# Two banks for the transposed scores and two for the attention's sums, in place of three and one

**Profile.** One profiled execution on the slowest core, in us unless ns is written; L12 is line 12 of the kernel. 1 busy time (PEld: TensorE's weight loads), 2 busy tenths in 40 slices (PEclk: granted clock), 3 DMA queues, 4 the chain that ended last, 5 costly groups with the idle time before them and its releaser, 6 DMA issues. The chain is left out here.

```text
span 2346.5 us, 43530 instructions
## 1 busy us (share of the span) xinstructions
PE 2101.2 (90%) x12268; PEld 1468.3 (63%) x12268; DVE 1719.8 (73%) x4995; ACT 1368.0 (58%) x3316; POOL 1307.6 (56%) x1478
## 2 busy tenths in 40 slices
PE   4898999999899899899989989983399999999698
PEld 2554665555555556466555555642399999999687
DVE  3676687678678668668767767836488888888498
ACT  1265555555565555555555556563288887788454
POOL 2355464754764666556475477454577777777000
PEclk7798998999999899899989999995699999999899
DMA  6556555546565555745555656515122222222575
GB/s 176 125 130 147 109 113 149 125 108 150 124 145 127 131 107 115 169 100 126 146 120 117 149 124 142 115 41 212 26 74 75 74 74 76 74 74 69 180 242 169
DMA packets 190406, 284.46 MB, mean 121 GB/s; under 512 B 54072, under 2 KB 111056, under 8 KB 190032
## 3 DMA queue, kind: packets, MB, share of 16 engines
q1 hardware_dynamic: 168608, 236.43, 42.6%
q0 software_dynamic: 17152, 35.81, 5.0%
q10 hardware_dynamic: 4416, 9.44, 1.1%
HBM read 100.03 MB, written 37.90 MB: 59 GB/s over the span
## 5 line engine op out<-in xcount | busy, mean ns | idle before, releaser
L544 ACT ACTIVATE probs<-scores_T 128x512 f32<-128x512 f32 (+3 forms) x1536 | 654.6, 492 | 246.0 <-PE scores_T L433 234.6
L783 POOL TENSOR_SCALAR_AFFINE_SELECT probs<-probs 128x256 f32<-128x256 f32 x512 | 205.4, 409 | 527.4 <-ACT probs L544 524.4
L492 PE MATMUL ring<-k_stack,q_stack_b 96*128 96x512 f32 (+3 forms) x1024 | 398.0, 431 | 21.6 <-DVE neg_part L691 9.8
L691 DVE TENSOR_REDUCE neg_part<-ring 128x1 f32<-128x512 f32 x512 | 333.6, 685 | 97.5 <-PE ring L492 94.5
L433 PE MATMUL scores_T<-q_stack_b,k_stack 98*128 98x512 f32 (+3 forms) x1024 | 320.7, 389 | 43.9 <-ACT probs L544 42.7
L450 PE MATMUL o_ps<-probs,v_ones 128*17 128x512 f32 (+3 forms) x3072 | 344.4, 522 | 1.7 <-POOL probs L783 1.5
L492 PEld LDWEIGHTS ring<-k_stack,q_stack_b 96*128 96x128 f32 x1024 | 193.5, 198 | 227.8 <-issue 72.8
L696 DVE CUSTOM_DVE_ANT_0 ring<-ring,mask 128x384 f32<-128x384 f32 (+3 forms) x512 | 243.7, 508 | 118.6 <-PE ring L492 116.5
L696 DVE CUSTOM_DVE_ANT_0 ring<-ring,mask,neg_part 128x384 f32<-128x384 f32 (+3 forms) x512 | 260.7, 555 | 66.2 <-PE ring L492 65.8
L1107 ACT ACTIVATE o_sb<-ht_ps,ln_b,ln_g 128x128 f32<-128x128 f32 x544 | 217.8, 450 | 84.7 <-PE ht_ps L1056 82.7
L433 PEld LDWEIGHTS scores_T<-q_stack_b,k_stack 98*128 98x128 f32 x1024 | 188.7, 201 | 98.8 <-ACT probs L544 76.8
(11 more groups left out here) (190 smaller groups left out, 4608.2 us busy)
## 6 DMA issues: line engine op xcount, KB each, us to landing
u_rot<-u SPq DMA_DIRECT2D x128, 256.0 KB
k_stack<-u_rot SPq DMA_DIRECT2D x128, 256.0 KB
lat_w<-lat_split SPq DMA_DIRECT2D x32, 512.0 KB
q_stack_a<-u_rot SPq DMA_DIRECT2D x64, 256.0 KB
q_stack_b<-u_rot SPq DMA_DIRECT2D x64, 256.0 KB
k_stack<-u SPq DMA_DIRECT2D x64, 256.0 KB
y<-y_rows SPq DMA_DIRECT2D x32, 512.0 KB, 6.6
x_raw<-in_xT SPq DMA_DIRECT2D x16, 512.0 KB, 6.1
```

Source lines behind the costliest of these rows:

```text
L492: nc.tensor.matmul(out[:, 0:k1 - k0], q_stack[qb // 4][0:3 * L, row_buf(n, qb // 4), h, P * (qb % 4):P * (qb % 4) + P], k_stack[0:3 * L, n ...
L544: nc.scalar.activation(probs[:, s % 2, h, cols], sc[(t + j) % 3][:, HALF - w:HALF], ACT.Exp).then_inc(exp_done, 1)
L691: nc.vector.tensor_reduce(neg_part[:, n % 2, part_col], src[:], AX_X, ALU.max, negate=True).then_inc(max_taken, 1)
L783: nc.gpsimd.affine_select(both, both, [[0, 2], [1, P]], ALU.is_ge, zero, base=0, channel_multiplier=-1).then_inc(kept, 1)
```

**Timings so far.**

- median of 3 executions: 2370.16 us (2356.79 to 2371.25)
- the profiled execution: 2348.22 us, span 2346.5 us
- TensorE busy: 2101.2 us (90%), weight loads 1468.3 us (63%)
- VectorE busy: 1719.8 us (73%)
- ScalarE busy: 1368.0 us (58%)
- GpSimd busy: 1307.6 us (56%)
- 800 to 1200 us, busy: TensorE 374.89, VectorE 284.44, ScalarE 226.07, GpSimd 233.03 us
- granted TensorE clock in that stretch: 0.93

**Reference program.**

```python
q_for_k = q_lat @ wqk_w.T + wqk_b                       # 32 latents per head
att = jnp.einsum('bhql,bhkl->bhqk', q_for_k, k_lat) * L ** (-0.5)
att = jnp.where(causal[None, None], att, -jnp.inf)
att = jax.nn.softmax(att, axis=-1)
y_lat = jnp.einsum('bhqk,bhkl->bhql', att, v_lat)       # then projections, residual, layernorm
x = _layernorm(x + _L0_attn_ref(x, ...), axis=-1)
x = _layernorm(x + _L0_ffn_ref(x, ...), axis=-1)        # 8 experts, top 2
```

**Patch.**

`scores_T` has two banks in place of three, and a score block waits for the exponential two blocks before it. `o_ps` has two, one for each half of the queries; a half's first product waits for the copy of the same half of the unit before. One more buffer is cleared at the start, and the waits for the constants count one more.

```diff
-        sc = [attention.enter_context(nc.psum_tensor(f"scores_T{i}", [P, HALF], F32)) for i in range(3)]
-        o_ps = attention.enter_context(nc.psum_tensor("o_ps", [P, HALF], F32))
+        sc = [attention.enter_context(nc.psum_tensor(f"scores_T{i}", [P, HALF], F32)) for i in range(2)]
+        o_ps = [attention.enter_context(nc.psum_tensor(f"o_ps{c}", [P, HALF], F32)) for c in range(2)]
...
                     for j, (kb, q0, w, cols) in enumerate(blocks):
-                        if t + j >= 3:
-                            pe.wait_ge(exp_done, t + j - 2)
-                        nc.tensor.matmul(sc[(t + j) % 3][:, HALF - w:HALF], k_stack[:, n % 2, h, P * kb:P * kb + P],
+                        if t + j >= 2:
+                            pe.wait_ge(exp_done, t + j - 1)
+                        nc.tensor.matmul(sc[(t + j) % 2][:, HALF - w:HALF], k_stack[:, n % 2, h, P * kb:P * kb + P],
...
-                    if s in (0, 2) and j == 0 and 2 * n + c:
-                        pe.wait_ge(o_moved, 2 * n + c)
+                    if s in (0, 2) and j == 0 and n:
+                        pe.wait_ge(o_moved, 2 * n + c - 1)
                     for h in range(HG):
-                        last = nc.tensor.matmul(o_ps[32 * h:32 * h + VW, q0 - HALF * c:HALF],
+                        last = nc.tensor.matmul(o_ps[c][32 * h:32 * h + VW, q0 - HALF * c:HALF],
...
-                        nc.scalar.activation(probs[:, s % 2, h, cols], sc[(t + j) % 3][:, HALF - w:HALF],
+                        nc.scalar.activation(probs[:, s % 2, h, cols], sc[(t + j) % 2][:, HALF - w:HALF],
                                              ACT.Exp).then_inc(exp_done, 1)
...
-                    nc.scalar.activation(o_sb[:, HALF * c:HALF * c + HALF], o_ps[:], ACT.Identity).then_inc(o_moved, 1)
+                    nc.scalar.activation(o_sb[:, HALF * c:HALF * c + HALF], o_ps[c][:], ACT.Identity).then_inc(o_moved, 1)
```

More of the change, by code:

```diff
@@ L427, in tensor_items @@
                         if n == 0:
-                            pe.wait_ge(consts_set, 3)
+                            pe.wait_ge(consts_set, 4)
                     c, blocks = step_blocks(s)
                     for j, (kb, q0, w, cols) in enumerate(blocks):
-                        if t + j >= 3:
-                            pe.wait_ge(exp_done, t + j - 2)
-                        nc.tensor.matmul(sc[(t + j) % 3][:, HALF - w:HALF], k_stack[:, n % 2, h, P * kb:P * kb + P],
+                        if t + j >= 2:
+                            pe.wait_ge(exp_done, t + j - 1)
+                        nc.tensor.matmul(sc[(t + j) % 2][:, HALF - w:HALF], k_stack[:, n % 2, h, P * kb:P * kb + P],
                                          q_stack[c][:, row_buf(n, c), h, q0 - HALF * c:q0 - HALF * c + w],
@@ L576, in scalar_items @@
                     if n == 0 and c == 0:
-                        act.wait_ge(consts_set, 3)
-                    nc.scalar.activation(o_sb[:, HALF * c:HALF * c + HALF], o_ps[:], ACT.Identity).then_inc(o_moved, 1)
+                        act.wait_ge(consts_set, 4)
+                    nc.scalar.activation(o_sb[:, HALF * c:HALF * c + HALF], o_ps[c][:], ACT.Identity).then_inc(o_moved, 1)
                 elif kind == "V":
@@ L828, in _ @@
                 nc.vector.memset(v_ones[:], 1.0).then_inc(consts_set, 1)
-                nc.vector.memset(o_ps[:], 0.0).then_inc(consts_set, 1)
+                for c in range(2):
+                    nc.vector.memset(o_ps[c][:], 0.0).then_inc(consts_set, 1)
                 nc.vector.memset(chosen[:], 0.0).then_inc(chosen_set, 1)
@@ L837, in _ @@
                 nc.gpsimd.memset(k_stack[3 * L:3 * L + 2, :, :, :].bitcast(F32), 1.0).then_inc(consts_set, 1)
-                pool.wait_ge(consts_set, 3)
+                pool.wait_ge(consts_set, 4)
                 gpsimd_items(pool, main, pool.to_reg(0.0))
```

**Estimate beforehand.** TensorE was taken to set the pace of the attention: about 58 us lost over 32 units, about a third taken back, so +40 us, and 0 to 5 us gained from the sums bank: 2408 us, range 2374 to 2450.

**After the run.** Change in run time: +1.4%.

The changed kernel took 2401.52 us (median of 10, 2394.58 to 2412.49), the one before 2371.26 us (median of 10, 2356.79 to 2377.65): a ratio of 1.0139, interval 1.0115 to 1.0163. It is 30 us slower.

A forecast was written before the change was run, and what follows sets the result against it.

The forecast's parts named there:

- the wait: Score matmuls in the attention: each block waits one exponential longer, 0.49 us each; in dense stretches this delays TensorE.
- The second sums bank is worth nothing: Products into `o_ps`: TensorE was never seen waiting for a copy of the sums, so gain only 0 to 5 us.
- The loss in one unit: Dense stretch of one unit, 1031 to 1046 us: about six of eleven heads lose 0.15 to 0.4 us, some 1.8 us.
- The multiplication by 32 units: Whole attention: the one unit's loss of some 1.8 us, taken over 32 units, gives about 58 us.
- The waits for exponentials should double: TensorE ahead of the score matmuls: its 42.7 us of waiting for exponentials should about double.
- Waits that exist take some back: Where TensorE waits for VectorE or an operand anyway: about a third of 58 us taken back, leaving +40 us.

**Why the prediction was right in its size and wrong in where the loss lies.**

The forecast was 2408 us, 38 us over a median of 2370 us; measured were 2401.52 us against 2371.26 us, 30 us more (ratio over all executions 1.0139).

**The main cause is the wait.** With two banks for the transposed scores, a head's second block may start only when the exponential of the second block before it, the one that used the same bank, has ended; with three banks it waited for one exponential less. TensorE sets the pace of the attention, so this adds to the time. With three banks left in place and only the wait made that tight, the kernel took 2401.45 us, 35 us over its own runs of the kernel before (2366.55 us; ratio 1.0170); with the two-bank wait ahead of the second block alone it took 2398.93 us, 32 us over (1.0154). In the traces every other pair of score matmuls in the dense stretch that was looked at is held up; a pair that took 0.63 us takes up to 0.99. In the kernel before, 374 of the 1536 score blocks had started ahead of the end of the exponential that the tighter wait is for; in the changed one none does, and 354 start within 0.1 us after it.

**The second sums bank is worth nothing: right as far as can be seen.** The argument was that no copy of the sums stands among what the contraction waited for. With two score banks and a single sums bank the kernel took 2395.96 us, ratio 1.0155, the same loss within the intervals (1.0116 to 1.0193 against 1.0115 to 1.0163). A gain of some microseconds would hide in them; there is no sign of one in the waits.

**The loss in one unit: right.** 1.8 us had been worked out from the timeline of one unit's dense stretch, the part of it from 1031 to 1046 us in which the score pairs follow each other closely (from the start of the tenth of its 24 pairs to that of the twenty-first); the same stretch grew by 1.83 us. Five of the eleven pairs lose 0.1 to 0.5 us each, where six with 0.15 to 0.4 had been expected.

**The multiplication by 32 units: wrong.** That step took one unit as a pattern for all and its dense stretch as the only one, 58 us before deductions. Over the first 31 units (in the last one the clocks differ between traces) this stretch grew by 29.6 us in the changed kernel's trace beside a second trace of the kernel before, and by 40.7 us beside the first: 1.0 and 1.3 us a unit, not 1.8. As time of the kernel it counts for less: with the tight wait in the dense stretch alone the loss is 15 us (2381.72 against 2366.55 us), where 40 were forecast. And in all other pairs alone it is 8 us (2372.68 against 2364.81 us; ratio 1.0048), where the forecast had none: the first steps of a unit have a dense stretch too.

Units come in four kinds, by the head group, since the products for the values and the projections fall at other places in each. Between the changed kernel and the second trace of before, the sum of the medians over the eight units of a kind is 0.2, -0.1, 1.2 and 1.1 us from the tenth pair on in the four kinds, and 0.4, 0.6, 0.2 and 0.0 us in the nine pairs ahead of it: eight times their sum, 3.6 us, is about 29 us. Beside the first trace of before the part from the tenth pair on has 0.3, 0.9, 0.8 and 0.9 us, so the split between the kinds is rough. The unit that was read is of the fourth kind. In the part that was read, the seven units of this kind ahead of the last each grew by 1.8 us (in the one that was read 0.86 us came back at the next operand wait), beside 0.6 us a unit in the first kind; the second and third depend on the trace (0.0 and 1.5 us, or 1.8 and 1.0). And the fourth kind loses nothing in its first nine pairs, where value products stand between the pairs. An overcount in the stretch that was looked at and a loss in the one that wasn't partly cancelled; the nearness of the total owes much to that luck.

**The waits for exponentials should double: wrong.** 42.7 us ahead of the matmuls became only 46.8. The rise stands in the row of the weight loads (76.8 to 119.7 us) and in the longer bars of the matmuls (389 to 417 ns in the mean); the idle time of both, over all the score blocks, went from 136.8 to 206.7 us, a half more and not twice.

**Waits that exist take some back: right.** A third of 58 us, some 18 us, was to come back. The row scores' waits for their operand and for two VectorE results fell from 37.5 to 18.7 us. With the tight wait in the dense stretch alone they are 19.0 us, so it is there that they are used up; with it everywhere else they are 31.5 us.

**What to carry to other kernels.**

How many buffers a pipeline needs is read where its pairs stand closest, not from the share of busy time: here ScalarE was busy 58% of the span and one bank less still cost 1.4%. Before a bank is moved, look at whether the receiving side waits at all; one that never waited pays nothing for it. And a schedule that repeats with small differences is to be sampled once in each of its kinds before a loss is multiplied: one of 32 units gave the wrong place and nearly the right sum.

The Trainium skill, "Perfetto Trace Analysis", section "Matmul Optimizations", advises to see that all eight PSUM banks are in use. The runs here say that use alone isn't the measure: with seven banks (two for scores, one for sums) the kernel took 2395.96 us, with all eight as the change laid them out 2401.52 us, no difference beyond the intervals, and with all eight as before some 30 us less.

**What the runs showed of the hardware that was not expected.**

Two executions of the same kernel, 2348.22 and 2362.71 us, differ by 14.5 us. In the changed kernel's trace it was 0.57. A trace beside a trace can thus show a difference of some ten microseconds that the change didn't make. Even a median over the eight units of one kind moved by up to 0.9 us with the trace of before that it was set beside.
